# Decoder layer on eight cores: joined score calls, first weights in halves, clearing on three engines and new orders

### Which function is being tuned?

```python
def attn(x, w_qkv, w_proj):
    q, k, v = heads(x @ w_qkv.T)
    a = softmax(rms_norm(q) @ rms_norm(k).T / 4)
    y = a @ v
    vn = v / norm(v)
    y = y - sum(y * vn) * vn
    return y @ w_proj.T

def xattn(x, ctx, ...):          # attention in blocks of 8 tokens
    q, k, v = x @ Wq.T + bq, ctx @ Wk.T + bk, ctx @ Wv.T + bv
    return blockwise(softmax(q @ k.T / 4) @ v)

def ffn(x, wg, wu, wd):          # int32 weights times 1/127
    return (silu(x @ wg.T) * (x @ wu.T)) @ wd.T

x = layernorm(x + attn(x, ...))
x = layernorm(x + xattn(x, ctx_1024, ...))
x = layernorm(x + ffn(x, ...))
```

### What does the change do?

- TensorE: `scores(t)` does both calls, eight matmuls, behind one set of waits, and signals once; both exponentials wait for that signal.
- The qkv weights come in halves of the contraction, one on ScalarE's DMA queue and one on SyncE's, 384 KB each; tile 0 is computed half by half.
- The clearing of `k_spread` is in quarters, three on VectorE, one on ScalarE; that of `v_spread` in halves.
- The biases are loaded early, on ScalarE's queue.
- `copy_odd` moves from VectorE to ScalarE.
- The tile of the warm-up matmuls has 128 columns, read four times over.
- The lists of all four compute engines are in new orders.

```diff
-        warm = place("warm", [P, WARM_COLS], F16)
+        warm = place("warm", [P, P], F16)
...
             load_x(0)
+            load_qkv_weights(1)
             load_x(1)
-            load_values_weights()
             load_x(2)
             load_x(3)
             load(wxkv, w_kv, "wxkv")
...
-            load_biases()
...
+            def load_qkv_weights(c):
+                act.dma_start(wqkv[:, c, :], w_qkv[:, c, :]).then_inc(sem(f"wqkv{c}"), 16)
...
+            def clear_keys(n):
+                act.wait_ge(sem("ident"), 1)
+                act.activation(quarter_of_keys(n).rearrange("p (a b) -> p a b", b=P), identf[:, :].unsqueeze(1).to_broadcast([P, NT * P // 32, P]),
+                               ACT.Copy, scale=0.0).then_inc(sem("k_zero_last"), 1)
...
+            def copy_odd(t):
+                act.wait_ge(sem("qk_turned"), t + 1)
+                if t >= 2:
+                    act.wait_ge(sem("scores_done"), t - 1)
+                act.activation(q_m[:, t % 2, :, 1, :], ps[:, QK_BANK[t], 0:D].rearrange("p (c t) -> p c t", c=C), ACT.Copy,
+                               scale=parity[:, 1:2]).then_inc(sem("q_odd"), 1)
...
             def exps(t, c):
-                act.wait_ge(sem("scores_done"), C * t + c + 1)
+                act.wait_ge(sem("scores_done"), t + 1)
...
-            load_queries_keys_weights()
+            load_qkv_weights(0)
             logs_and_exps()
+            clear_keys(3)
+            load_biases()
+            square_values(0)
             square(0)
             copy_values(0)
-            square_values(0)
+            copy_values(1)
...
-            def clear_keys():
-                dve.memset(k_spread[:, :, :, :].rearrange("p c h t -> p (c h t)"), 0.0).then_inc(sem("k_zero"), 1)
+            def clear_keys(n):
+                dve.memset(quarter_of_keys(n), 0.0).then_inc(sem("k_zero"), 1)
...
             warm_tile()
-            clear_keys()
+            for n in range(3):
+                clear_keys(n)
             parities()
+            sum_values(0)
             sum_squares(0)
-            sum_values(0)
             newton(0)
-            invert_values(0)
             normalise(0)
...
             residual3(2)
+            statistics3(2)
             residual3(3)
-            statistics3(2)
+            spread3(2)
             statistics3(3)
-            spread3(2)
             spread3(3)
...
-            def scores(t, c):
-                if t == 0 and c == 0:
+            def scores(t):
+                if t == 0:
                     pe.wait_ge(sem("v_out"), NT)
                     pe.wait_ge(sem("v_squares"), NT)
                 else:
-                    pe.wait_ge(sem("exp_done"), C * t + c)
...
+                    pe.wait_ge(sem("exp_done"), C * t)
...
-            qk(0)
-            v(0)
-            qk(1)
+            qkv_first(0)
+            qkv_second(0)
             v(1)
             v(2)
+            v(3)
+            qk(1)
             turn_qk(0)
             keys(0)
             keys(1)
             turn_qk(1)
-            v(3)
             values(0)
-            scores(0, 0)
+            scores(0)
             qk(2)
-            scores(0, 1)
-            qk(3)
-            scores(1, 0)
             weighted_values(0, 0)
             weighted_values(0, 1)
+            scores(1)
+            turn_y(0)
             values(1)
-            scores(1, 1)
-            turn_y(0)
+            qk(3)
             turn_qk(2)
+            turn_left(0)
             weighted_values(1, 0)
+            weighted_values(1, 1)
+            scores(2)
...
             turn_p(2)
+            turn_x2(1)
             cross_values(2)
             turn_p(3)
-            turn_x2(1)
+            gate_up(0, 0)
             cross_values(3)
-            gate_up(0, 0)
             gate_up(0, 1)
...
```

More of the change, by code:

```diff
@@ L214, in weights_float, with quarter_of_keys @@
             eng.tensor_copy(w[:, :, :], raw[:, :, :]).then_inc(sem("w_float"), 1)
+        def quarter_of_keys(n):
+            half = H // C // 2
+            return k_spread[:, n // 2, half * (n % 2):half * (n % 2 + 1), :].rearrange("p h t -> p (h t)")
         @block.sync
@@ L222, in load_ctx @@
                 sp.dma_start(ctx_in[:, t, :, :].rearrange("p c t -> p (c t)"), ctx_feat[t, :, :]).then_inc(sem("ctx_in"), 16)
[L224 to L232, removed]
+            def load_qkv_weights(c):
+                sp.dma_start(wqkv[:, c, :], w_qkv[:, c, :]).then_inc(sem(f"wqkv{c}"), 16)
             def load(w, src, name):
@@ L242, in spread_keys @@
                     sp.wait_ge(sem(f"k_feat{c}"), 1)
-                sp.wait_ge(sem("k_zero"), 1)
+                sp.wait_ge(sem("k_zero"), 3)
+                sp.wait_ge(sem("k_zero_last"), 1)
                 for h in range(H // C):
@@ L251, in spread_values @@
                 sp.wait_ge(sem("ones"), 1)
-                sp.wait_ge(sem("v_zero"), 1)
+                sp.wait_ge(sem("v_zero"), 2)
                 for g in range(G):
@@ L286, in _, with load_qkv_weights @@
         def _(act):
-            def load_queries_keys_weights():
-                for c in range(C):
-                    act.dma_start(wqkv[:, c, 0:2 * D], w_qkv[:, c, 0:2 * D]).then_inc(sem(f"wqk{c}"), 16)
+            def load_qkv_weights(c):
+                act.dma_start(wqkv[:, c, :], w_qkv[:, c, :]).then_inc(sem(f"wqkv{c}"), 16)
             def logs_and_exps():
@@ L295, in silus, with load_biases @@
                 act.preload_act_table_set("silu_and_others")
+            def clear_keys(n):
+                act.wait_ge(sem("ident"), 1)
+                act.activation(quarter_of_keys(n).rearrange("p (a b) -> p a b", b=P), identf[:, :].unsqueeze(1).to_broadcast([P, NT * P // 32, P]),
+                               ACT.Copy, scale=0.0).then_inc(sem("k_zero_last"), 1)
+            def load_biases():
+                act.dma_start(bias_qk[:, 0:C], b_q.rearrange("o (c p) -> p (o c)", p=P),
+                              allow_slow_non_contiguous=True).then_inc(sem("bias"), 16)
+                act.dma_start(bias_qk[:, C:2 * C], b_kv[:, 0:D].rearrange("o (c p) -> p (o c)", p=P),
+                              allow_slow_non_contiguous=True).then_inc(sem("bias"), 16)
+                act.dma_start(bias_v[:, :], b_kv[:, D:2 * D].to_broadcast([P, D])).then_inc(sem("bias"), 16)
             def square(t):
@@ L418, in _ @@
             square(1)
-            copy_values(1)
             square_values(1)
-            copy_values(2)
             log_mean(1)
+            exp_root(1)
             copy_even(0)
-            exp_root(1)
-            copy_keys(0)
             square_values(2)
             key_feat(0)
+            copy_keys(0)
+            copy_values(2)
+            copy_odd(0)
+            copy_values(3)
+            square_values(3)
             copy_keys(1)
+            exps(0, 0)
+            exps(0, 1)
@@ L429, in _ @@
+            copy_odd(1)
             copy_even(1)
-            square_values(3)
-            copy_values(3)
-            exps(0, 0)
             square(2)
-            exps(0, 1)
+            copy_strips(0)
             log_mean(2)
             exp_root(2)
+            exps(1, 0)
+            exps(1, 1)
             square(3)
-            exps(1, 0)
-            copy_strips(0)
+            copy_keys(2)
+            copy_odd(2)
+            copy_even(2)
             log_mean(3)
             exp_root(3)
-            exps(1, 1)
@@ L443, in _ @@
-            copy_even(2)
-            copy_keys(2)
+            copy_strips(1)
+            y_feat(0)
+            exps(2, 0)
+            exps(2, 1)
             copy_even(3)
             copy_keys(3)
[L447 to L450, removed]
+            copy_odd(3)
+            copy_strips(2)
+            y_feat(1)
+            x1_feat(0)
             exps(3, 0)
-            y_feat(1)
-            copy_strips(2)
             exps(3, 1)
-            x1_feat(0)
+            query_feat(0)
@@ L456, in _ @@
             copy_strips(3)
-            query_feat(0)
+            x1_feat(1)
             y_feat(2)
-            x1_feat(1)
+            query_feat(1)
             block_exp(0)
             y_feat(3)
-            query_feat(1)
             copy_p(0)
+            block_exp(1)
             x1_feat(2)
-            block_exp(1)
+            copy_p(1)
             query_feat(2)
             x1_feat(3)
-            copy_p(1)
             query_feat(3)
+            x2_high(0)
             block_exp(2)
-            x2_high(0)
@@ L472, in _ @@
             copy_p(2)
+            x2_high(1)
             block_exp(3)
             copy_p(3)
-            x2_high(1)
             silus()
             gate(0, 0)
+            hidden_high(0, 0)
+            x2_high(2)
             gate(0, 1)
-            x2_high(2)
             x2_high(3)
-            hidden_high(0, 0)
+            gate(0, 2)
             hidden_high(0, 1)
-            gate(0, 2)
+            gate(1, 0)
             hidden_high(0, 2)
-            gate(1, 0)
             gate(1, 1)
```

(171 more changed lines are left out.)

15 lines of the change are left out of this document (removed).

### What did one profiled run look like?

The page is one execution under the profiler, slowest core; times in us unless marked ns, Lnnn a source line. Parts: engine busy times, 40 slices in busy tenths (PEclk is TensorE's granted clock), DMA queues, the critical chain, the costliest instruction groups (busy, mean ns, idle before and its releaser), DMA issues.

```text
span 86.4 us, 1941 instructions; the slowest of 8 cores (86.2 to 86.4 us)
## 1 busy us (share of the span) xinstructions
PE 74.5 (86%) x728; PEld 52.3 (60%) x728; DVE 57.6 (67%) x142; ACT 40.9 (47%) x83; POOL 36.4 (42%) x58
## 2 busy tenths in 40 slices
PE   2997979999999997999988999994889999999300
PEld 1333545485338664557947857652589999999200
DVE  2599989975156596553888696979666633368860
ACT  2302386362589388576425617265632954750000
POOL 5998013020964223530552223231462196569040
PEclk9999999999999999999999999999999999999985
DMA  1889989999993012313100000000000000000122
GB/s 13 254 185 320 290 98 242 260 287 313 320 284 115 0 40 44 72 21 62 33 8 0 0 0 0 11 0 0 0 8 0 0 0 0 0 0 0 61 92 90
DMA packets 7112, 7.62 MB, mean 88 GB/s; under 512 B 3392, under 2 KB 5824, under 8 KB 7104
## 3 DMA queue, kind: packets, MB, share of 16 engines
q1 hardware_dynamic: 6816, 6.98, 30.3%
q10 hardware_dynamic: 288, 0.52, 1.9%
HBM read 5.90 MB, written 0.52 MB: 74 GB/s over the span
## 4 chain that ended last, share of the span: by engine, by line
PE 69%; DVE 14%; ACT 6%; issue 5%; POOL 1%; POOLq 1%; ACTq 0%; DVEq 0%
PE ps L1051 13%; DVE k_spread L577 8%; PE ps L1067 7%; PE ps L917 6%; PE ps L993 5%; PE ps L886 4%; PE ps L935 4%; PE ps L971 4%; PE ps L1008 4%; PE ps L964 4%; PE ps L956 4%; PE ps L902 2%; ACT e L342 2%; PE ps L1025 2%; PE ps L1015 2%
## 5 line engine op out<-in xcount | busy, mean ns | idle before, releaser
L496 POOL TENSOR_TENSOR rstd<-ve,minus_half 128x1 f32<-128x1 f32 x12 | 6.6, 550 | 12.1 <-DVE ve L663 12.1
L342 ACT ACTIVATE e<-ps 128x1024 f32<-128x1024 f32 x8 | 8.2, 1025 | 5.2 <-PE ps L917 5.0
L202 POOL TENSOR_TENSOR hid_lo<-hid,hid_hi 128x512 fp32r<-128x512 f32 x6 | 7.7, 1296 | 5.2 <-ACT hid_hi L408 5.2
L886 PE MATMUL ps<-wqkv,x_in 128*128 128x512 f32 x16 | 8.1, 620 | 0.1
L577 DVE MEMSET k_spread<- 128x8192 f32 x1 | 6.9, 6885 | 1.6 <-issue 1.6
L741 DVE SCALAR_TENSOR_TENSOR hid<-ps,silu 128x512 f32<-128x512 f32 x6 | 4.1, 690 | 5.7 <-ACT silu L403 4.6
L667 DVE TENSOR_SCALAR x_tok<-x_tok,mv,rstd 128x256 f32<-128x256 f32 x12 | 5.3, 439 | 2.3 <-POOL rstd L496 2.0
L1051 PE MATMUL ps<-x_hi,wgate 128*128 128x256 f32 x24 | 6.1, 289 | 0.5 <-issue 0.5
L657 DVE BATCH_NORM_STATS2 st<-x_tok 128x6 f32<-128x256 f32 x12 | 5.0, 424 | 2.2 <-POOL x_tok L196 2.1
L182 POOL TENSOR_TENSOR y_along<-v_one,y_dot 128x256 f32<-128x256 f32 x4 | 2.5, 620 | 9.2 <-DVE y_dot L647 9.2
L917 PE MATMUL ps<-q_m,k_t 32*128 32x256 f32 x64 | 5.7, 426 | 0.7 <-ACT k_t L327 0.3
(11 more groups left out here) (108 smaller groups left out, 191.5 us busy)
## 6 DMA issues: line engine op xcount, KB each, us to landing
igate<-in_w_gate SPq DMA_DIRECT2D x1, 768.0 KB, 8.3
iup<-in_w_up SPq DMA_DIRECT2D x1, 768.0 KB, 10.2
idown<-in_w_down SPq DMA_DIRECT2D x1, 768.0 KB, 12.8
v_spread<-v_rows SPq DMA_DIRECT2D x16, 34.0 KB, 2.0
wqkv<-in_w_qkv ACTq DMA_DIRECT2D x2, 256.0 KB, 4.4
x_in<-in_x_feat SPq DMA_DIRECT2D x4, 128.0 KB, 4.9
wxkv<-in_w_kv SPq DMA_DIRECT2D x1, 512.0 KB, 6.6
ctx_in<-in_ctx_feat SPq DMA_DIRECT2D x4, 128.0 KB, 6.1
```

The lines of the kernel that those rows point to most:

```text
L202: eng.tensor_tensor(hid_lo[:, k, :, :, :].rearrange("p j t k -> p (j t k)"), hid[:, k % 2, :], f32(hid_hi[:, k, :, :, :].rearrange("p j t ...
L342: act.activation(e[:, t % 2, c, :, :], ps[:, 0:ROWS, c * D:(c + 1) * D], ACT.Exp, scale=SCORE_SCALE / 4)\
L496: pool.tensor_tensor(rstd[n - 1][:, t:t + 1], ve[n - 1][:, t:t + 1], minus_half[:, :], ALU.pow).then_inc(sem(f"rstd{n}"), 1)
L886: i = pe.matmul(ps[:, QK_BANK[t], :], x_in[:, t, c, :], wqkv[:, c, 0:2 * D], start=c == 0, stop=c == C - 1)
```

### How long did it take before?

| what | value |
|---|---|
| time, median of 3 | 90.01 us (89.65 to 90.1) |
| the profiled execution's own time | 89.53 us |
| its span, slowest core | 86.4 us |
| TensorE busy | 74.5 us, 86% |
| VectorE, ScalarE, GpSimd busy | 57.6, 40.9, 36.4 us |
| TensorE busy from 10.0 to 13.2 us | 2.42 of 3.20 us |
| TensorE busy from 13.2 to 31.8 us | 18.60 of 18.60 us |
| TensorE busy from 31.8 to 54.0 us | 20.83 of 22.20 us |
| TensorE busy from 54.0 to 63.0 us | 7.18 of 9.00 us |
| TensorE busy from 63.0 to 80.7 us | 17.62 of 17.70 us |
| after TensorE's last matmul | 5.7 us |
| granted clock of the cores | 0.979 to 0.999 |

### Did it help?

Slower: a run takes 0.74% more time than it did.

The changed kernel takes 90.88 us in the median (89.59 to 92.23, 20 runs); the kernel before, on the same chip, 89.77 us (89.27 to 98.13, 20 runs). The ratio is 1.0074, with a 95% interval of 1.0037 to 1.0110: slower by 0.7%. The forecast was 88.0 us. The ratios compare executions in the chip's faster state alone, which leaves out those in which a pair of cores stands at a granted clock of about 0.83 almost from start to end and also 12 of the changed kernel's 20, so the quotient of the two medians, 1.012, is higher than the ratio.

A forecast was written before the change was run, and what follows sets the result against it. TensorE has almost no idle time after the first projections, so only the gaps and the start can win: 1.0 - 0.5 + 1.3 + 0.2 = 2.0 us, from 90.0 to 88.0 us. The range is 86.6 to 90.0 us.

The forecast's parts named there:

- rival: Joined scores serialise TensorE, ScalarE, TensorE in every tile, 1.5 us stalls in three tiles; 92.0 us; chance of over 0.5% slower 0.15.
- the start: Before the first turn of queries and keys: shorter VectorE clearing starts its chain earlier, TensorE idles less; gain about 1.0 us.
- The middle: Score calls of tiles 2 and 3: joined calls wait for exponentials and odd copies, 0.5 to 1 us each; loss 0.5 us.
- the gaps ahead of the feed-forward part: TensorE's 1.9 us of waits for block exponentials, p_t and first gate call, over half filled by other work; gain 1.3 us.
- The tail: At the kernel's end: the statistics of tile 2 leave the way of tile 3; gain 0.2 us.

### Why was the prediction wrong?

The prediction added up four terms, from 90.0 down to 88.0 us, and had one rival. The term that failed is the start. The main cause of the measured loss is that the three bias loads, put ahead of the other inputs, make the inputs late: with these loads alone put back the changed kernel took 0.976 of the kernel before instead of 1.007.

**The start: forecast a gain of 1.0 us, measured a loss.** The prediction said that the start is "bounded by TensorE itself" once VectorE's clearing is shorter. It took the arrival of the inputs as given, although the change moves loads. The first key matmul of the cross-attention started at 13.6 us on all cores before; in the changed kernel it started at 17.0 to 17.5 us on six of eight, behind waits for x, the weights and the context of up to 4.1 us. That it now stands behind v(3), the projection of the last tile's values and 0.9 us of work, accounts for about a quarter of the shift; the rest, 2.5 to 3 us, is loss in place of the gain of 1.0 us. VectorE's chain did start earlier, as forecast, by 0.7 us (the sums of squares at 9.41 us instead of 10.14).

**The main cause is the early loading of the biases.** With the three bias loads put back behind the context and everything else kept, the changed kernel took 87.97 us, 0.976 of the kernel before (0.972 to 0.981), instead of 1.007: about 2.8 us. Moving the same loads forward in the kernel before, with nothing else changed, took it to 94.84 us, 1.055 (1.045 to 1.064). The loads are 130 KB of 7.6 MB, but 544 packets of the two small ones carry 2 KB, and with them early in the kernel before, one core's DMA engines moved 139 GB/s at a busy share of 0.80 from 6 to 10 us, against 275 GB/s at 0.91 without. Issued on SyncE's own queue, as early, they cost no less (92.1 us). The Trainium skill, "DMA: Bandwidth & Descriptors", section "Issuing engines are not separate DMA queues", says that transfers started by different engines "will ultimately run on the same 16 DMA engines and interleave with each other": by that rule a second queue is no way around the first, and the runs agree. With only the two small loads put back the time was 89.69 us (0.998 of before), so roughly a third of the 2.8 us hangs on them and the rest on bias_v, one row of 1 KB copied to 128 partitions in 144 packets. What in the DMA engines makes these loads so dear, bias_v above all, stays open.

**What the prediction had no term for: the clock.** Behind a wait of 4.13 us TensorE's granted clock fell to 0.50, which is 1.2 GHz, and eight key matmuls took 6.71 us instead of 3.60. So the slowest core pays a wait of 4 us and 3.1 us more, and the time is that of the slowest core. That fits what the Trainium skill says in "TensorE: Matmul & The Clock Gate", section "Part 1: The HAM clock gate (the "warmup" mystery)", that an idle engine goes to half rate and that activity releases it. In the kernel before with early biases it was 3.3 us of shift and 1.8 us of clock, together the 5.1 us between the spans, 86.4 and 91.5. Slow matmuls stand at the very start too: on three cores of the changed kernel the first projections behind waits of 1.3 to 1.9 us took 2.04 us for two instead of 1.10. In all 20 executions of the changed kernel the slowest core's mean clock is 0.947 to 0.986.

**The weights in halves: not the cause of the loss, but not free.** Putting them back to loads of 256 KB, with the biases still early, gave 90.99 us, 1.012 (1.002 to 1.021), against 90.88. With halves of 384 KB, though, TensorE's first projection waited up to 1.9 us for its weights (2.8 us with the biases late), and at most 0.7 us without the halves. Whether the old weights would win more once the biases are late was not tried.

**The middle and the gaps ahead of the feed-forward part: forecast +0.8 us together, measured about 1.1, and by another way.** The prediction booked a loss of 0.5 us for the joined scores and a gain of 1.3 us from gaps that other work fills. From the first key matmul to the last down matmul it took 67.1 us before and 65.1 us now; without v(3), which only moved, that is 1.1 us. But TensorE's idle time in this stretch rose, from 3.3 to 3.8 us. In the middle, scores behind one set of waits stood 0.2 us for a copy, and the idle time around the scores fell from 0.8 to 0.4 us: the joined call, and the exponentials that wait for all of it, did not serialise the engines. Ahead of the feed-forward part the waits for p_t, p_tok and the first gate call went only from 1.9 to 1.6 us, and new waits for the norm of x came, of 0.4 and 0.8 us. What shrank is the matmuls' own time, for which the prediction had no term: the same 64 score matmuls took 5.7 us in eight calls and 4.6 us in four, the mean of one 426 and 399 ns. So that the two terms together came out near the forecast is luck. The split is read from the trace of one core, and neither part was tried by itself. The rival, that the scores would serialise the engines, and with a time of 92.0 us, named the right side for a wrong reason.

**The tail: forecast 0.2 us, measured 0.5**, from the end of the last matmul to the end of the span: 86.2 - 80.7 = 5.5 us before, 84.5 - 79.5 = 5.0 us now, both on core 2. Over all cores it was 5.5 to 5.7 us before and is 4.9 to 5.5 us now.

**The start as it could have been.** On a core with the biases late that waited only 0.7 us for inputs, the keys started at 12.84 us, 0.8 us earlier than before and with v(3) already done: 0.8 + 0.9 = 1.7 us. With 1.1 and 0.5 that is 3.3 us, and this core ended at 82.8 us instead of 86.2, 3.4 us. The kernel as a whole shows 2.1 us of it even with the biases late: two cores waited 2.2 and 2.8 us for the first weights, ran their next matmuls at nearly twice the time, and ended at 87.3 and 86.5 us. That 87.97 us lies beside the forecast of 88.0 is therefore no proof of its terms. Before, VectorE's long clearing, which ended at 10 us, hid such differences: cores that had waited up to 1.4 us for weights all started the keys at 13.6 us. With it shorter, the first loads are on the path of every core, and their arrival differs from core to core. That the clearing hid it is read from the traces; no kernel with the long clearing back was run.

### What carries over to other kernels?

When a change shortens the chain that bounds the start, ask what it was hiding: the inputs come next, on every core with its own luck, and the order of the first loads has to be priced as that of the engines is. Small or scattered loads go behind everything that is needed earlier, on whatever queue, and neither their bytes nor their packets alone give their price: 544 packets for 2 KB cost about a third of the 2.8 us here, 144 packets for 128 KB the rest. A wait for DMA costs TensorE its own length and, where the clock falls behind it, half as much again or more (3.1 and 1.8 us, 4.1 and 3.1 us here). And look at busy and idle time apart before saying which mechanism gave a gain.

### What did the runs show of the hardware?

The norm on VectorE (L678, a tensor_scalar of 128x256 in SBUF) took 0.41 us at its shortest and up to 1.53 us beside GpSimd. On core 1 of the changed kernel, VectorE and then GpSimd:

```profile
52.51 1.53 DVE L678 TENSOR_SCALAR x_tok<-x_tok,mv,rstd 128x256 f32<-128x256 f32 x1
```

```profile
52.43 1.46 POOL L214 CAST wup<-iup 128x1536 fp32r<-128x1536 int32 x1
```

The two ran in the same stretch, and the norm ended just behind the cast. Another took 0.92 us beside an addition of 0.73 us on GpSimd. Its mean rose from 0.44 us before to 0.72 us. TensorE waits 0.8 us for the one ahead of the last turn of x2, which took 1.35 us beside a GpSimd operation of 1.27 us. The longest is 1.53 us on all eight cores; the overlap as its cause was not tried by itself.

A granted clock of 0.50 in a stretch goes with matmuls of about twice the time (1.06 us in the median for a 128x512 one, instead of 0.59). On one core with the biases late the matmuls behind a wait of 2.2 us were that slow too, 1.91 us for two instead of 1.12, while the record of the granted clock stood at 1.00. On another core of the same execution the same 1.91 us went with a record of 0.53 to 0.62. So a record of 1.00 did not rule out slow matmuls here, and the durations have to be read beside it.
